# Three unread wide products per gathered block, fixed rows by plain transfers, and one more one-hot tile

### What is the reference?

```
I    = sum_h idx_w[h] * relu(q_i[h] @ k_i.T)        # +inf for the last 64 keys, -inf for later keys
idx  = top_k(I, 96)                                 # 64 local keys and NSEL = 32 chosen ones
key  = rotated softplus((x @ W_kr)[idx]), (x @ W_dkv)[idx] @ W_uk
attn = softmax((q_c . key_c + q_r . key_r) * scale)
out  = (attn @ value[idx]) @ W_out
```

### Which lines change?

Tile 3 joins the one-hot tiles, so its 32 gathers go and each of its blocks gets 4 x 3 wide products; the tables of key parts grow to the new `KTM` only if the largest one-hot tile changes, which it does not. The chosen rows of blocks 0 to 3 are written by four plain transfers on the sync queue, and 16 gathers of tile 0 go. In each gathered block TensorE computes two wide products into `psK` ahead of the transposes and one (four at the end) into `psP` ahead of the transposes of the probabilities; nothing reads them.

```diff
-ONE_HOT = (1, 2, 4)
+ONE_HOT = (1, 2, 3, 4)
...
+FIXED = LW // QB
+WARM_K, WARM_P, WARM_T = 2, 1, 4
...
-        again += [(s_g[i], 64 * len(range(i, len(ring_block), RING))) for i in range(NCH)]
+        again += [(s_g[i], 64 * len(range(i + RING, len(ring_block), RING))) for i in range(FIXED)]
...
+                sp.wait_ge(s["kr_out"], 16)
+                same = bass.AP(key_rows_h, LW * (DR + CKV), [[DR + CKV, NSEL], [0, FIXED * GPB], [1, DR + CKV]])
+                for a in range(GPB):
+                    to = G[NSEL * a:NSEL * (a + 1), 0:FIXED * GW].rearrange("r (k n) -> r k n", n=KW)
+                    sp.dma_start(to[:, :, DR:], same).then_inc(s["kr_out"], 16)
                 sp.wait_ge(s["val_out"], 32)
...
-                        for g in range(NG):
+                        for g in range(FIXED * GPB if t == 0 else 0, NG):
...
-                    pe.wait_ge(s["g_rot"], ring_order(n) + 1)
                     if n >= 1:
                         pe.wait_ge(s["k_ev"], n)
                     else:
                         pe.wait_ge(s["lT_cp"], NT // 4)
+                    keep_warm(psK, WARM_K)
+                    pe.wait_ge(s["g_rot"], ring_order(n) + 1)
...
                 def p_transpose(n):
-                    pe.wait_ge(s["p_nrm"], n + 1)
                     if n >= 1:
                         pe.wait_ge(s["p_cp"], n)
                     if n >= 2:
                         pe.wait_ge(s["o_cp"], n - 1)
+                    if n // NB not in ONE_HOT:
+                        keep_warm(psP, WARM_P if n + LAG_T < NT * NB else WARM_T)
+                    pe.wait_ge(s["p_nrm"], n + 1)
...
-                    dve.wait_ge(s_g[o % RING], 64 * (o // RING + 1))
+                    if o < FIXED:
+                        dve.wait_ge(s["kr_out"], 16 + 16 * GPB)
+                    else:
+                        dve.wait_ge(s_g[o % RING], 64 * (o // RING + (1 if o % RING >= FIXED else 0)))
```

More of the change, by code:

```diff
@@ L249, in sem @@
             return ctx.enter_context(nc.semaphore(name))
-        key_rows = nc.dram_tensor("key_rows", (L, DR + CKV), F32, kind="Internal").ap()
+        key_rows_h = nc.dram_tensor("key_rows", (L, DR + CKV), F32, kind="Internal")
+        key_rows = key_rows_h.ap()
         val_rows_h = nc.dram_tensor("val_rows", (PAD + L, CKV), F32, kind="Internal")
```

### What does the profiler show before the change?

One profiled execution on the slowest core, in us unless ns is written; L12 is line 12 of the kernel. 1 busy time (PEld: TensorE's weight loads), 2 busy tenths in 40 slices (PEclk: granted clock), 3 DMA queues, 4 the chain that ended last, 5 costly groups with the idle time before them and its releaser, 6 DMA issues.

```text
span 1265.5 us, 17003 instructions
## 1 busy us (share of the span) xinstructions
PE 945.7 (75%) x5505; PEld 571.0 (45%) x5505; DVE 682.0 (54%) x2043; ACT 482.8 (38%) x1337; POOL 477.2 (38%) x508
## 2 busy tenths in 40 slices
PE   7447394863999978888888669357299997988985
PEld 3223162531656645555445335234176573344443
DVE  4457290732878866564857349254122214857773
ACT  5234160422545654444545237032144221424420
POOL 4715417063360466565562630714500004310110
PEclk9565595765897875766767667555555998978987
DMA  7100011010010011110110000100160151000000
GB/s 207 38 6 22 21 38 34 19 30 15 21 41 7 18 26 24 23 25 23 23 23 16 22 17 4 27 12 17 24 172 3 58 135 32 0 1 9 1 9 17
DMA packets 57718, 39.92 MB, mean 32 GB/s; under 512 B 25408, under 2 KB 48672, under 8 KB 57504
## 3 DMA queue, kind: packets, MB, share of 16 engines
q1 hardware_dynamic: 40608, 21.82, 6.5%
q0 software_dynamic: 14336, 15.72, 5.4%
q10 hardware_dynamic: 2688, 1.31, 0.4%
HBM read 33.31 MB, written 5.54 MB: 31 GB/s over the span
## 4 chain that ended last, share of the span: by engine, by line
PE 53%; another core or an unknown queue 17%; issue 10%; ACT 9%; DVE 7%; DMA 1%; SPq 1%; POOL 1%; ACTq 0%; POOLq 0%; DVEq 0%
PE psI L613 5%; PE psK L701 5%; PE psX L773 5%; PE psK L689 4%; PE psP L756 4%; PE psP L763 4%; PE psP L745 4%; PE psS L732 3%; PE psS L1656 3%; PE psS L735 3%; ACT R L850 2%; DVE G L1831 2%; PE psM L675 2%; ACT Q L931 1%
## 5 line engine op out<-in xcount | busy, mean ns | idle before, releaser
L579 POOL DMA_INDIRECT G<-key_rows,idx x368 | 355.7, 967 | 448.6 <-DVEq L1088 252.5
L978 ACT ACTIVATE PT<-psP 128x256 f32<-128x256 f32 x128 | 48.9, 382 | 439.4 <-remote 252.7
L613 PE MATMUL psI<-kiT,qiT 64*128 64x512 f32 (+5 forms) x320 | 113.1, 728 | 54.2 <-ACT R L850 37.1
L1254 DVE CUSTOM_DVE_ANT_0 S<-psS,cst 128x208 f32<-128x208 f32 x128 | 47.3, 369 | 185.6 <-remote 141.5
L745 PE MATMUL psP<-cst,PR 128*128 128x128 f32 x256 | 72.1, 376 | 75.9 <-ACT ot_region L985 59.5
L732 PE MATMUL psS<-KT,Q 96*32 96x128 f32 x1024 | 82.6, 351 | 54.7 <-issue 54.5
L689 PE MATMUL psK<-cst,G 128*96 128x128 f32 x368 | 86.2, 377 | 21.6 <-issue 16.0
L745 PEld LDWEIGHTS psP<-cst,PR 128*128 128x128 f32 x256 | 38.6, 194 | 111.9 <-issue 101.9
L1061 DVE SCALAR_TENSOR_TENSOR SC<-R,w_i,SC 128x512 f32<-128x512 f32 (+5 forms) x120 | 78.5, 654 | 12.2 <-issue 8.1
L735 PE MATMUL psS<-klocT,Q 64*128 64x80 f32 x256 | 72.5, 370 | 13.1 <-issue 13.1
L850 ACT ACTIVATE R<-psI 128x512 f32<-128x512 f32 (+5 forms) x160 | 71.8, 496 | 25.8 <-remote 13.9
(11 more groups left out here) (334 smaller groups left out, 1800.2 us busy)
## 6 DMA issues: line engine op xcount, KB each, us to landing
G<-key_rows,idx POOLq DMA_INDIRECT x368
rtmp<-idx_rows SPq DMA_DIRECT2D x24, 128.0 KB
xslots<-zrow SPq DMA_DIRECT2D x4, 320.0 KB, 9.2
SC<-xslots SPq DMA_DIRECT2D x8, 160.0 KB
yslots<-SC ACTq DMA_DIRECT2D x8, 160.0 KB, 2.7
V<-val_rows SPq DMA_DIRECT2D x15, 80.0 KB
xr<-in_x SPq DMA_DIRECT2D x1, 1024.0 KB, 9.3
qiT<-in_w_gate SPq DMA_DIRECT2D x4, 256.0 KB, 3.9
```

The lines of the kernel that those rows point to most:

```text
L579: pool.indirect_dma_start(ring[o % RING][:, g % GPB, DR:], None, key_rows, bass.IndirectOffsetOnAxis(ap=idx[:, t, g:g + 1], axis=0),).then ...
L613: pe.matmul(psI[i][:, 0:w], lhs, kiT[64 * i:64 * i + 64, CH * c:CH * c + w], start=True, stop=True).then_inc(s["i_mm"], 1)
```

### How long did it take before?

| | |
|---|---|
| time, median of 3 runs | 1274.15 us (1272.95 to 1277.57) |
| profiled execution | 1267.28 us |
| its span | 1265.5 us |
| TensorE busy | 945.7 us (75%), 5505 matmuls |
| VectorE busy | 682.0 us (54%) |
| ScalarE busy | 482.8 us (38%) |
| GpSimd busy | 477.2 us (38%) |
| mean granted TensorE clock | 0.724 of full speed |

### What did the forecast say?

Gathered tiles were taken as bound by a loop of half-clock TensorE, GpSimd's gathers and VectorE's top-k. Gains of 40, 30, 29 and 10 us less 18 gave 91; less 15 for stalls, 1197 us, range 1135 to 1262.

### What happened to the run time?

The kernel now needs 0.89% more time.

The changed kernel takes 1283.43 us (median of 13 runs, 1278.96 to 1293.10); the kernel before, in the same 13 rounds, 1274.15 us. The ratio is 1.0089, with a 95% interval of 1.0056 to 1.0122: slower by 0.9%, where 1197 us had been forecast.

What follows compares the result with a forecast made beforehand.

Steps and rivals of the forecast that it cites:

- start and tiles 0 to 3: Early stages: 29 us gained from tile 3's gather burst, 10 from halving the first, 18 lost to one-hot products.
- slow spells elsewhere: Under later gather bursts: similar stalls stay and may grow when TensorE arrives earlier; 15 us taken back.
- a faster clock in tiles 5 to 15: Gathered tiles: unread wide products raise TensorE's clock, gaining 40 us in five middle tiles and 30 from 690 to 940 us.
- The way it could end on the other side: Whole kernel: clock stays low or burst stalls set the end; near 1340 us, 1300 if half hides; slower 0.16.

### Why was the prediction wrong?

The forecast was 1197 us, a gain of 77; the kernel became 0.9% slower (1283.43 us, ratio 1.0089). Its terms beside the measured stages of the two profiles, in us:

| part of the sum | forecast | measured |
|---|---|---|
| start and tiles 0 to 3: a run of gathers gone, tile 3's products added | -21 | -29.3 |
| slow spells elsewhere (measured: tile 4) | +15 | +38.7 |
| a faster clock in tiles 5 to 15 | -70 | +9.6 |
| the layers behind | none | -4.7 |

The second and third rows failed. The second is what made the kernel slower than it was; the third is the larger part of the gap to the forecast. (Added up, the forecast's terms give 1198 us.)

**What made the kernel slower.** Moving tile 3 to one-hot products took its eight blocks out of the ring of gathered rows. Most of tile 7's 32 gathers had stopped after every four until tile 3's blocks came free; now all 32 ran unbroken for 40 us, one every 1.25 us, and in this run TensorE dropped to one instruction per 0.70 us until GpSimd had stopped. Tile 4's stage, in which this falls, went from 51.6 to 90.3 us, which returned 38.7 of the 41.6 us gained earlier. Four runs show it. With 5.5 us of fills put after each four of these gathers and nothing else changed, the stage took 53.1 us and the kernel was 1.0% faster than before. With the old wait put back on tile 7 alone it was also 1.0% faster. With tile 3 gathered again, the other two parts kept, it was 0.5% faster. And with such fills in the runs of tiles 5 and 6 as well, tiles 2 to 4 together took 157 us instead of 253, and the kernel was 3.8% faster than before.

**Right: the early gain.** Forecast were 29 us from the end of tile 3's run of gathers and 10 us from halving the first run, less 18 for tile 3's one-hot products. The first output projection came 41.6 us earlier; 5.5 of that remained with tile 3 gathered again, so the run was worth some 36. Tiles 2 and 3 then took 12 us more, which leaves 29.3 for the 21 forecast. The mechanism was read rightly from the trace: TensorE hardly issues while a run of gathers lasts, and without tile 3's run that stop is gone.

**Wrong: the price of slow spells elsewhere.** The forecast took back 15 us because stalls under the later runs "may grow when TensorE arrives earlier". The step that failed is that it had no term for a run that the change itself makes unbroken: it did not ask which gathers lose a wait when eight ring places come free. That could be read before. GpSimd's idle time ahead of tile 7's gathers (2.77 us at 345.4) ended with TensorE's use of tile 3, and tile 4's stage, in which most of them ran, had no slow spell (TensorE was busy for all of its 51.5 us); the unbroken runs of tiles 5 (182.8 to 222.9 us) and 6 (259.1 to 300.1 us) each had one, as in these pieces of the chain of the kernel before:

```profile
216.28 2.43 issue
...
265.59 40.05 another core or an unknown queue
```

The waits looked like a cost to GpSimd; they kept TensorE running.

**Wrong: 70 us from the clock.** The forecast had the clock rise to 0.95 in the middle tiles, at 0.69 us of products per block, for 40 us there and 30 late; +8.8 and +0.8 us were measured. The clock did rise: in tiles 5 to 10 it is 0.82, against 0.66 with the wide products taken out, and in tiles 11 to 15 0.72 against 0.56. The Trainium skill, TensorE: Matmul & The Clock Gate, section "What's actually happening", says that the clock is throttled by default and activity releases it; these runs agree. Two terms were mis-sized. The clock came to 0.82 and not 0.95. And the price of the products was taken from nine one-hot products in a row at full clock, 0.23 us each; in tiles 5 to 10 they occupy TensorE for 55.2 us, 0.40 us for each of the 139 recorded, or 1.15 us per block. The rest of its work there fell from 260.4 us without them to 254.0 - 55.2 = 198.8: some 62 us given back, 55 taken, and the stretch is 302.1 us with them and 302.9 without. Twice as many lengthened it to 316.0, in an execution 9 us above that kernel's median. In tiles 11 to 15, 126 of the 307.9 us lie in three unbroken runs of 33 to 35 indirect transfers, in which TensorE crawls or waits at either clock; with the wide products that stretch is 7 us shorter than without, no more. All in all the products are worth about 12 us to the changed kernel (ratio 1.0089 with them, 1.0184 without), and the intervals of the two ratios overlap. Why tiles 5 to 10 take 302.9 us without the products, where the kernel before took 293.3, stays open.

**The way it could end on the other side** was named: stalls in runs of gathers setting the end, while all wide products are paid at half speed. It was put near 1340 us, or 1300 if half hides (its own figures, 1274 + 130 - 21, give 1383 and 1318), and slower had a chance of 0.16. Slower is what came, but only in part by that way: the rival had the old stalls stay, and not a new one of 38.7 us, and taking the products out made nothing faster.

**Open.** Why a run of gathers slows TensorE was not settled. A late load of code does not fit: the instruction queues moved nothing between 324 and 376 us of the changed kernel, and TensorE was back at its pace from 368. A rest of 5.5 us after each four gathers prevents the slow spell; whether a lower rate without rests would, how short a rest may be, and whether other transfers do the same, was not tried.

### What carries over to other kernels?

Before freeing a buffer or a queue, look for the engine whose wait ends with it: a wait on an engine off the critical path may be what protects the engine on it. When a profile has stretches in which an engine "issues" at a crawl for no reason shown, line up their ends with the other engines' runs, and test by breaking that run without changing its amount. And price filler work where it will run, between other instructions and at the clock of that stretch, not back to back at the best clock.

### What did the runs show of the hardware?

In the unbroken runs of tiles 5, 6 and 7 of the changed kernel, 32 indirect gathers at one per 1.25 us, TensorE fell to one instruction, weight load or matmul of whatever width, per 0.70 us or a small multiple of it. This began 8 to 10 us into a run and ended some 4 to 6 us after GpSimd's last transfer. A run of 16 (tile 12, 649.8 to 669.7 us) showed it too. In the kernel before, under the runs of tiles 3 and 14, TensorE instead stood for 29.4 and 31.9 us in waits whose releaser the profile does not show. The other engines' instructions kept their lengths: ScalarE's 128x512 copies out of PSUM took 0.575 us inside and outside such spells, VectorE's one-hot comparisons 0.34 and 0.35 us. With 5.5 us of fills by GpSimd after each four gathers it did not happen: 157 us instead of 253 for three stages, with the same gathers.

The Trainium skill, SBUF — State Buffer, section "Who interferes with whom", gives TensorE read ports of its own and says that a DMA never contends with a compute engine. Here TensorE did slow down while GpSimd's indirect transfers ran, 90.3 us for a stage that took 53.1 with rests between them; whether SBUF has a part in it no run shows, and the measurement decides.
